# MLA attention and FP4 FFN on one core: transposes for the f32 context, its halves summed on VectorE, and gated rows quantized two tiles later in the tail

### What is the reference?

```python
h = layernorm(x)
c_q, c_kv = h @ W_DQ + b_DQ, h @ W_DKV + b_DKV            # 32 wide each
q = concat(c_q @ W_UQ + b_UQ, c_q @ W_QR + b_QR)          # 8 heads, 128 + 32
k = concat(c_kv @ W_UK + b_UK, h @ W_KR + b_KR)
v = c_kv @ W_UV + b_UV
x = x + softmax(q @ k.T / sqrt(160)) @ v @ W_O + b_O
g = layernorm(x)
gate, up = fp4(g) @ fp4(w_gate).T, fp4(g) @ fp4(w_up).T   # 352 wide
x = x + fp4(silu(gate) * up) @ fp4(w_down).T
```

### Which lines change?

The three f32 context tiles are turned by transposes into 128 columns each instead of products with `both_halves`, and VectorE adds their two halves (`whole_sum`) before it normalizes. The products with the values are dealt to other steps (`F_TILES`, `P_TILES`, `F_NEXT`). In a head's VectorE order, `move_context`, `variance2`, `normalize_whole`, `normalize_x2` and `q.divide` stand earlier and `up` later. In the tail, the hidden rows of tile i-2 instead of i-1 are quantized with tile i; gate and up stand after the store on VectorE and ahead of the next context's transposes on TensorE, and the loops have one more pass. `x2` keeps 8 tiles instead of 4.

```diff
@@ -96,16 +96,17 @@
     NRING = 6
     NSPLIT = 5
     SPLIT = NSPLIT * P - HALF
-    F_TILES = {4: (0, 3), 7: (3, 6)}
-    P_TILES = {5: (0, 2), 6: (2, 4)}
-    P_TILES_NEXT = {1: (4, 6), 2: (6, 8)}
+    F_TILES = {4: (0, 2), 6: (2, 5)}
+    P_TILES = {5: (0, 2), 7: (2, 4)}
+    P_TILES_NEXT = {0: (4, 6), 2: (6, 8)}
+    F_NEXT = 5
     WIDE = D + I
     FW = 2 * DC
     QK = 3 * DC + 2
     IK = [(k, min(P, I - k)) for k in range(0, I, P)]
     NIK = len(IK)
     NB_H = I // FP4_BLOCK
-    NX2 = 4
+    NX2 = NT
     PLEAD = NSTEP + 8
     W = DC + 1
     GROUPS = [(g, min(3, H - g)) for g in range(0, H, 3)]
@@ -154,7 +155,6 @@
         wdown_raw = sb("wdown_raw", [P, I])
 
 
-        both_halves = sb("both_halves", [P, W])
         absorb = sb("absorb", [P, 2, H, W], F32R)
         wvo = sb("wvo", [P, H * DC // P, D])
         bias_out = sb("bias_out", [P, D])
@@ -205,6 +205,7 @@
 
         prob_hi = prob[:, :, :].bitcast(BF16).rearrange("p r (n two) -> p r n two", two=2)[:, :, :, 1]
         ctx_sum = sb("ctx_sum", [P, NSPLIT, DC])
+        whole_sum = sb("whole_sum", [P, NT - NSPLIT, W])
         ctx_t = sb("ctx_t", [P, HALF - SPLIT])
         row_sum_inv = sb("row_sum_inv", [P, 2, NSPLIT])
         context = [sb(f"context{i}", [P, NT, H * DC]) for i in range(2)]
@@ -268,7 +269,7 @@
         split_used, whole_used = sem("split_used"), sem("whole_used")
         ctx_moved, ctx_turned = sem("ctx_moved"), sem("ctx_turned")
         values_used = [sem(f"values_used{i}") for i in range(2)]
-        chain_h = Chain(sem("chain_h"), 2)
+        chain_h = Chain(sem("chain_h"), 3)
 
         ctx_transposed, ctx_t_ready = sem("ctx_transposed"), sem("ctx_t_ready")
         attn_out, x2_ready = sem("attn_out"), sem("x2_ready")
@@ -283,7 +284,7 @@
 
 
         N_DOWN_W, N_UP_W, N_FFN_W = 10, 10, 5
-        N_CONSTS = 19
+        N_CONSTS = 16
 
         W_TURNED = 3 * DC + 2
 
@@ -763,15 +764,15 @@
                     copy_shift(0)
             all_batches(batch)
             copy_context_t((B - 1) * NT, TAIL[0])
-            for k in range(NT + 2):
+            for k in range(NT + 3):
                 i = (B - 1) * NT + k
                 if k < NT + 1:
                     copy_xq_t(i - 1, TAIL[2])
+                    tanh(i - 1, TAIL[3])
                 if k + 1 < NT:
                     copy_context_t(i + 1, TAIL[0])
-                if k < NT + 1:
-                    tanh(i - 1, TAIL[3])
-                copy_hq_t(i - 2, TAIL[5])
+                if k != 1:
+                    copy_hq_t(i - 2 if k == 0 else i - 3, TAIL[5])
 
 
         @block.vector
@@ -898,9 +899,10 @@
                 chain_h.n = 1
                 dve.wait_ge(ctx_turned, n + 1)
                 rest = NT - NSPLIT
-                acc = values_ps[1][:, 0:rest * FW].rearrange("p (s c) -> p s c", c=FW)
-                chain_h.link(nc.vector.reciprocal(row_sum_inv[:, 1, 0:rest], acc[:, :, DC]))
-                nc.vector.tensor_tensor(context[par][:, NSPLIT:NT, h * DC:(h + 1) * DC], acc[:, :, 0:DC],
+                halves = values_ps[1][:, 0:rest * P].rearrange("p (s k c) -> p s c k", s=rest, k=2)
+                chain_h.link(nc.vector.tensor_reduce(whole_sum[:, :, :], halves[:, :, 0:W, :], AX.X, ALU.add))
+                chain_h.link(nc.vector.reciprocal(row_sum_inv[:, 1, 0:rest], whole_sum[:, :, DC]))
+                nc.vector.tensor_tensor(context[par][:, NSPLIT:NT, h * DC:(h + 1) * DC], whole_sum[:, :, 0:DC],
                                         row_sum_inv[:, 1, 0:rest].unsqueeze(2).to_broadcast([P, rest, DC]),
                                         ALU.mult).then_inc(values_used[1], 1)
 
@@ -940,13 +942,13 @@
                 nc.vector.scalar_tensor_tensor(out=hidden, in0=gated[:, :], scalar=0.5, in1=up_ps[:, 0:I],
                                                op0=ALU.mult, op1=ALU.mult).then_inc(hidden_ready, 1)
 
-            def largest(i, q):
+            def largest(i, q, lag=1):
 
                 chain_q.begin(dve, i)
                 if q is not quantize_hidden:
                     dve.wait_ge(x2n_ready, i + 1)
                 if q is not quantize_x:
-                    dve.wait_ge(hidden_ready, i)
+                    dve.wait_ge(hidden_ready, i - lag + 1)
                 q.largest()
 
             def store_quantized(i, q):
@@ -1025,39 +1027,41 @@
                             cq_low(b + 1, nxt, 0, miscA)
                     if weights:
                         wquant.scales()
+                    if before:
+                        move_context(n - 1)
                     if s1:
                         chain_v.wait()
                         if last and h >= H - 1:
                             nc.vector.memset(pair_max[:, 0:NT], 0.0)
                     reduce_probe(3)
-                    if before:
-                        move_context(n - 1)
                     if s1:
                         aggregate2()
+                        variance2(i)
                     if not (last and h + 1 >= H):
                         split_maxima(n + 1, h + 1)
-                    if s1:
-                        variance2(i)
+                    if s2:
+                        gate(i - 1, STEADY[3])
                     if h == 0 and not last:
                         row_statistics(b + 1, 1)
                     if weights:
                         wquant.invert()
                     reduce_probe(4)
-                    if s2:
-                        gate(i - 1, STEADY[3])
-                        up(i - 1, STEADY[4])
                     if before:
                         normalize_whole(*before)
+                    if s2:
+                        up(i - 1, STEADY[4])
+                    if s1:
+                        normalize_x2(h, i)
                     if h == 0 and not last:
                         statistics(b + 1)
                     if weights:
                         wquant.divide()
                     reduce_probe(5)
                     if s1:
-                        normalize_x2(h, i)
                         largest(i, q)
                         q.scales()
                         q.invert()
+                        q.divide()
                     if weights:
                         wquant.exponents()
                     reduce_probe(6)
@@ -1071,7 +1075,6 @@
                         if h == 5:
                             split_values(b + 1, nxt, miscB)
                     if s1:
-                        q.divide()
                         q.exponents()
                         q.steps()
                     if weights:
@@ -1087,11 +1090,6 @@
                     if weights:
                         chain_s.mark(wquant.store())
 
-            nc.vector.memset(both_halves[:, :], 0.0).then_inc(consts_ready, 1)
-            dve.wait_ge(consts_ready, N_CONSTS - 2)
-            for k in range(2):
-                at = slice(k * FW, k * FW + W)
-                nc.vector.tensor_copy(both_halves[at, :], ident[at, at]).then_inc(consts_ready, 1)
             row_statistics(0, 0)
             row_statistics(0, 1)
             statistics(0)
@@ -1157,15 +1155,13 @@
             nc.vector.memset(pair_max[:, 0:NT], 0.0)
             aggregate2()
             variance2((B - 1) * NT)
-            for k in range(NT + 1):
+            for k in range(NT + 2):
                 i = (B - 1) * NT + k
                 s1, following = k < NT, k + 1 < NT
-                q = quantize_both if s1 else quantize_hidden
+                q = quantize_x if k == 0 else quantize_both if s1 else quantize_hidden
                 if s1:
                     normalize_x2(k, i)
-                gate(i - 1, TAIL[3])
-                up(i - 1, TAIL[4])
-                largest(i, q)
+                largest(i, q, 2)
                 if following:
                     front(k + 1)
                 q.scales()
@@ -1178,10 +1174,15 @@
                 q.divide()
                 q.exponents()
                 q.steps()
-                add_out((i - 2) // NT, (i - 2) % NT, i - 2, TAIL[6])
+                if k != 1:
+                    out_tile = i - 2 if k == 0 else i - 3
+                    add_out(out_tile // NT, out_tile % NT, out_tile, TAIL[6])
                 q.add()
                 q.subtract()
                 store_quantized(i, q)
+                if k < NT + 1:
+                    gate(i - 1, TAIL[3])
+                    up(i - 1, TAIL[4])
             add_out(B - 1, NT - 1, B * NT - 1, TAIL[6])
 
 
@@ -1300,7 +1301,7 @@
             def turn_values(n):
                 pe.wait_ge(ctx_moved, n + 1)
                 for k in range(NT - NSPLIT):
-                    last = mm(values_ps[1][:, k * FW:k * FW + W], ctx_t[:, k * P:(k + 1) * P], both_halves[:, :], start=True, stop=True)
+                    last = tr(values_ps[1][:, k * P:(k + 1) * P], ctx_t[:, k * P:(k + 1) * P], ident[:, :])
                 last.then_inc(ctx_turned, 1)
 
             def turn_context(b, j, par, dst):
@@ -1328,8 +1329,8 @@
```

(32 more changed lines are left out.)

### What does the profiler show before the change?

One profiled execution on the slowest core, in us unless ns is written; L12 is line 12 of the kernel. 1 busy time (PEld: TensorE's weight loads), 2 busy tenths in 40 slices (PEclk: granted clock), 3 DMA queues, 4 the chain that ended last, 5 costly groups with the idle time before them and its releaser, 6 DMA issues.

```text
span 1497.4 us, 32151 instructions
## 1 busy us (share of the span) xinstructions
PE 1341.1 (90%) x10401; PEld 869.8 (58%) x10401; DVE 1099.4 (73%) x2972; ACT 1022.3 (68%) x2147; POOL 942.2 (63%) x1695
## 2 busy tenths in 40 slices
PE   6589999999999999999999999999999999999655
PEld 4355565656666565656665666666665666666433
DVE  3266666777887778777887788777887788777665
ACT  3268778877778777876777677877777777776111
POOL 3056667766776667766776667766776677778210
PEclk7679999999999999999999999999999999999765
DMA  2210011101110111101110111101110111000000
GB/s 73 67 37 25 12 48 46 36 5 57 47 34 23 43 41 39 34 5 57 47 34 23 45 40 42 31 6 56 46 34 9 47 43 37 17 9 9 14 11 9
DMA packets 58653, 50.06 MB, mean 33 GB/s; under 512 B 15621, under 2 KB 43078, under 8 KB 58488
## 3 DMA queue, kind: packets, MB, share of 16 engines
q1 hardware_dynamic: 58488, 48.03, 11.4%
HBM read 10.04 MB, written 4.19 MB: 10 GB/s over the span
## 4 chain that ended last, share of the span: by engine, by line
PE 48%; DVE 32%; issue 10%; ACT 7%; POOL 2%; SPq 1%; DVEq 0%; ACTq 0%; DMA 0%; POOLq 0%
PE values_ps L1297 11%; DVE pair_max L866 9%; PE scores_ps L1269 9%; PE rowmax_ps L1252 7%; ACT above L625 4%; DVE wide_q L348 3%; DVE quant L323 3%; DVE quant L339 3%; PE miscA L1326 2%; DVE wide L940 2%; PE miscB L1329 2%; DVE quant L329 2%; DVE gated L934 2%; PE miscB L1316 2%; PE miscB L1309 1%
## 5 line engine op out<-in xcount | busy, mean ns | idle before, releaser
L567 POOL TENSOR_TENSOR prob_lo<-prob 128x256 f16<-128x256 f32 x1024 | 632.3, 638 | 441.4 <-ACT above L625 438.3
L675 ACT ACTIVATE prob<-scores_ps 128x512 f32<-128x512 f32 x1024 | 612.3, 601 | 213.0 <-PE scores_ps L1269 208.9
L866 DVE CUSTOM_DVE_ANT_0 pair_max<-rowmax_ps,above 128x512 f32<-128x512 f32 x512 | 351.9, 687 | 242.6 <-ACT above L625 231.9
L1269 PE MATMUL scores_ps<-cq,kk 100*128 100x512 f32 x1024 | 402.6, 466 | 13.1 <-ACT prob L675 12.3
L625 ACT ACTIVATE above<-rowmax_ps 128x512 f32<-128x512 f32 x512 | 304.5, 595 | 24.0 <-PE rowmax_ps L1252 21.8
L569 POOL TENSOR_TENSOR prob_lo<-prob 128x128 f16<-128x128 f32 x512 | 241.6, 472 | 4.5 <-ACT prob L675 4.5
L1269 PEld LDWEIGHTS scores_ps<-cq,kk 100*128 100x128 f32 x1024 | 172.9, 192 | 122.2 <-issue 54.1
L1297 PE MATMUL values_ps<-prob,c_full 128*64 128x384 f32 x1024 | 223.2, 515 | 16.2 <-DVE context L903 16.2
L1252 PE MATMUL rowmax_ps<-kk,cq 98*128 98x512 f32 x512 | 215.6, 421 | 21.6 <-DVE row_max L866 21.5
L1252 PE MATMUL rowmax_ps<-kk_diff,cq 98*128 98x512 f32 x512 | 208.3, 407 | 8.5 <-DMA kk_diff<-stage_hi 8.2
L1283 PE MATMUL values_ps<-cval,prob 128*128 128x65 f16 x2560 | 183.6, 194 | 7.7 <-POOL prob_lo L569 7.2
(11 more groups left out here) (207 smaller groups left out, 1798.0 us busy)
## 6 DMA issues: line engine op xcount, KB each, us to landing
kk<-stage_hi SPq DMA_DIRECT2D x128, 66.0 KB
kk<-stage_hi SPq DMA_DIRECT2D x128, 64.0 KB
kk<-stage_lo SPq DMA_DIRECT2D x128, 64.0 KB
kk_diff<-stage_hi SPq DMA_DIRECT2D x64, 66.0 KB
x_in<-in_L_attn_h_t_dram SPq DMA_DIRECT2D x8, 512.0 KB, 4.3
x_res<-in_L_attn_h_t_dram SPq DMA_DIRECT2D x64, 64.0 KB, 1.9
out_dram<-y SPq DMA_DIRECT2D x64, 64.0 KB
cq<-cq SPq DMA_DIRECT2D x8, 392.0 KB
```

Of the source, the lines that this page charges most:

```text
L567: pool.tensor_tensor(prob_lo[:, r, part], prob[:, r, part], prob_hi[:, r, part], ALU.subtract)
L675: nc.scalar.activation(prob[:, u % 2 * NRING + tile % NRING, :], scores_ps[u % 2][:, :], ACT.Exp).then_inc(prob_ready, 1)
L866: nc.vector.tensor_tensor_reduce(out=pair_max[:, :], in0=rowmax_ps[1][:, :], in1=above[:, j % 2, :], scale=1.0, scalar=LOWEST, op0=ALU.add ...
L1269: mm(to[:, :], kk[h][:, t * P:(t + 1) * P], cq[par][h % 2][:, cols(half)], start=True, stop=True)\
```

### What were the times without the change?

| | |
|---|---|
| time, median of 3 (lowest to highest) | 1498.83 us (1497.79 to 1498.96) |
| the profiled execution: time, span | 1499.34 us, 1497.4 us |
| busy: TensorE, VectorE, ScalarE, GpSimd | 1341.1, 1099.4, 1022.3, 942.2 us |
| TensorE busy, 640 to 1180 us | 507.3 of 540 us, clock 1.00 |
| one tail tile, 1414.80 to 1425.96 us: length | 11.16 us |
| busy in it: TensorE, VectorE, ScalarE | 6.62, 6.56, 1.63 us, clock 0.55 |

### What happened to the run time?

Run time went down by 4.0%.

| | before | after |
|---|---|---|
| time, median (lowest to highest) | 1498.89 us (1497.79 to 1498.98) | 1438.22 us (1437.84 to 1442.05) |
| ratio, 95% interval | | 0.9603 (0.9586 to 0.9619) |
| span of the profiled execution | 1497.4 us | 1436.2 us |
| start to the last whole context (head 64) | 1395.8 us | 1339.6 us |
| from there to the end (the tail) | 101.6 us | 96.6 us |

The change takes 60.7 us away, where 8 were forecast. The heads give 56.1 us, the tail 5.1. First the page's chain of work that ended last, by engine: before, then after.

The account below looks back on a forecast made before the run. The prediction took TensorE as nearly full in the 64 heads. Transposes (8 us) and waits (8 us) gave about -16 us, the tail about +8: together -8, 1491 us, range 1474 to 1504.

Parts of the forecast that it names:

- half of one wait: Heads: normalizing the context ahead of the up product lets TensorE go on sooner; half of 16.2 us counted, 8 us gained.
- The later split products give slack against GpSimd: Heads: value products dealt to later steps give TensorE slack against GpSimd; no size was given.
- The transposes were to give 0.1 to 0.2 us a head: Heads: transposes replace six passes turning the f32 context on TensorE; 64 x 0.12 = 8 us gained.
- Slower, if the new reduction costs VectorE what TensorE saves: Rival: new reduction and reordered probes cost VectorE TensorE's saving, only the tail's 8 us remain: 1507 us; chance slower 0.23.
- The tail was to lose 8 us: Tail, some 100 us: loop stays serial, down product ends later, last hidden rows need their own quantization; about +8 us.
- From the end of the store to the residual: Tail, each tile: the same pieces stay in series between these two points, still about 6.2 us.
- The predicted wait for the down product: Tail: down product ends 3.2 us behind the residual, output sum stands at 2.65; 0.5 us more in each of five tiles.
- The last pass for the hidden rows: Tail's end: the last hidden rows need a quantization of their own, about 5.5 us more.
- The first pass: Tail's start: the first pass of the loop is made some 0.5 us shorter.

### Why the prediction missed the size by seven times

The prediction said 1491 us, 8 less than before: 16 us gained in the 64 heads, 8 lost in the tail, the loop over the last batch's eight tiles. Measured were 1438.22 against 1498.89 us, ratio 0.9603 (0.9586 to 0.9619), outside its range of 1474 to 1504. In the traces the heads gained 56.1 us and the tail 5.1.

**The main cause.** In each head a part of the time was set by VectorE, which reduces the probes and quantizes the rows of the feed-forward part between them, while TensorE waited for the results. Of the chain of work that ended last, 32% lay on VectorE before and 13% after. Two reorderings shortened that part. With the new order of VectorE's work alone (context moved and normalized earlier, gate earlier, rows normalized and divided earlier, the up product later) the kernel took 1459.47 us against 1496.24, a ratio of 0.9752. With the products of values dealt to other steps alone, so that three tiles of them stand ahead of the transpose of the quantized rows, it took 1461.94 us, a ratio of 0.9758. VectorE's share of the chain was 22% and 17% in these two. Neither takes work from TensorE. Both together, with the new tail, took 1439.58 against 1496.19 us, 56.6 us less. Over 48 heads in the middle, where the granted clock is 1.00 in every trace, they gained 32.6 and 24.9 us alone and 45.3 together, out of 1005.9.

**The new order was priced by half of one wait, the 16.2 us for the context.** The step that failed was to read one wait of TensorE as the worth of the new order. TensorE's waits in the heads were 20.4 us for the quantized rows, 18.5 for the probe maxima and 16.2 for the context; the prediction took 8 us from the last and left the first two out. The first vanished, the second fell to 9.5, the third only to 15.1. And waits were less than the whole: with the products dealt anew alone, the waits for VectorE and GpSimd fell by 20.4 + 17.7 + 6.6 - 14.9 = 30 us, while the last context came 36 us earlier. About 3 of the other 6 us are the clock: in a trace with the heads of before, one clock dip in the first batch instead of two brought the last context 3.3 us earlier. With VectorE's new order alone the gap is wider: over the 48 heads the named waits fell by some 21 us and the time by 32.6. What the rest is, the waits do not name. The chain's share by engine, on the page of before, had given room for a gain of this size.

**The products dealt to other steps had no price.** "The later split products give slack against GpSimd" is all that the prediction says of them, and this step failed as well. The wait for GpSimd was 7.2 us and fell to 0.6 with that dealing alone, but the kernel became 36 us faster by it, since the waits for VectorE's quantized rows (20.4 us) and probe maxima (18.5 to 0.8) went.

**The transposes were to give 0.1 to 0.2 us a head.** The sum used 0.12 us; measured were 0.26 (0.59 us for the six passes, 0.33 for the three transposes, at the full clock). The sign of its effect was wrong. Alone the transposes and the sum of halves made the kernel slower, 1525.54 against 1496.24 us: the sum stood behind gate and up on the chain to TensorE's wait for the context, which grew from 16.2 to 66.8 us. With everything else of the change around them they are worth nothing that shows in the time (0.9603 with, 0.9617 without, intervals overlapping). In the heads they still cost: over the 48 heads at clock 1.00 the changed kernel took 965.2 us, and 960.6 with the products put back. Between these two traces this is covered by a clock dip in the first batch and a slower clock in the tail of the trace without them. The prediction was right that the kernel gets faster, but half of its gain in the heads stood on this term. So the gain is the order's, and the transposes, which the change is also named for, are no part of it. The Trainium skill, TensorE: Matmul & The Clock Gate, Part 4: PE-mode transpose, has about 275 ns for a 128 x 128 transpose of bf16 within a kernel; the f32 ones here took 271 ns each, pipelined to 0.33 us for three, so the trace agrees in size.

**Slower, if the new reduction costs VectorE what TensorE saves.** This rival described what the transposes and the sum did alone, and more than it said: 27 us slower by the ratio 1.0183. It did not arise in the whole change, because the context is normalized ahead of the up product there, which took most of this wait off: with the context moved and normalized earlier, and gate and the variance with it, the wait of 16.2 us was gone and the kernel took 1484.53 against 1496.19 us.

**The parts do not add.** The ratios of the four parts alone give +27 (transposes and sum), -37 (VectorE's order), -36 (products dealt anew) and -3 us (tail), together -49; measured were -59 in the ratio. The two reorderings overlap: with the tail they would give 76 and gave 57. Of the transposes' 27 us some 5 are left in their company.

**The tail was to lose 8 us.** It went from 101.6 to 96.6 us. The structure was read rightly: gate and up leave VectorE's part, and the loop stays serial, as the attention product moves behind them; VectorE idles 3.5 us for it. From the end of the store to the residual the prediction had 6.2 us; in the kernel with the tail alone changed it was 6.0 in a tile at the low clock. The predicted wait for the down product is there where the clock is low, 0.44 us against 0.5 forecast, with a tile of 11.25 us against 11.16 before (the prediction had 11.7). The last pass for the hidden rows took 5.2 us against 5.5. Two terms failed. The first pass, quantizing only 128 columns, ended 7.3 us behind the last context instead of 11.7, 4.3 us less, where the prediction had 0.5; a part of this is the clock too, as it ended 9.2 us behind in the two other kernels with this tail and 10.2 to 12.2 in the five traces with the old one. And the prediction kept the lower clock throughout: in the changed kernel it rises within each tile from the second on, the attention product takes 0.68 instead of 1.19 us, and six tiles take 61.5 instead of 66.7 us. The tail changed alone gave a ratio of 0.998 (0.9968 to 0.9992), and in the two other kernels with this tail it took 99.9 and 100.1 us at mean clocks of 0.66 and 0.64, where the changed kernel had 0.74 and the kernel before 0.59. But the old tail took 99.9 to 101.9 us in five traces (clock 0.59 to 0.66), 99.9 in one of them, so the traces leave no part of the 5 us firm. The runs of the tail alone do: 1 to 5 us faster. The rest went with the clock, and what sets it here was not tried.

**What stays open.** Of the order on VectorE, 12 of 37 us belong to the context's place, with gate and the variance moved too, by the medians (by 48 heads of the traces, 13.9 of 32.6); that the earlier normalization and division bring the rest was found by difference, not run alone. The products were dealt to other steps in one edit of five places, and which of them counts was not run apart. The clock dips in the first batch, some 6 of the 56 us, rest on single traces: the mean granted clock between 100 and 300 us was 0.97 before, 1.00 after and 0.98 in all six kernels tried, whatever part of the change they had. One of the six has the very heads of before and shows one dip less. Whether the order or chance removed the last one was not settled.

### What carries over to other kernels?

An engine that is busy for 90% need not be the bound: read the chain of waits by engine, and walk it through one period, before pricing a wait. If it runs through another engine for a third of the time, as through VectorE here, the order of VectorE's work, and independent products placed where TensorE waits for it, can be worth more than passes saved. Before adding an instruction to one engine to save passes on another, look at what stands between it and the next wait: the same transposes and sum cost 27 us behind gate and up, and some 5 us ahead of up.

Engines here keep the order in which they were given their work, so a ready instruction stands behind one that is not. VectorE stood 3.5 us for the attention product in the tail with its quantization ready behind it. The Trainium skill, PSUM — Partial Sum Buffer, Engine vs sequencer instructions, says the same of VectorE's queue, strict first in, first out; by it, and by the trace, the order in the program is a quantity to tune.

### What was not expected of the hardware?

TensorE's granted clock changed twice within each of the like tiles of the changed kernel's tail, from the third on, and was low where TensorE was busiest. Two stretches of one tile (us from start to end, length, then busy time of TensorE, its weight loads, VectorE, ScalarE and GpSimd, granted clock, DMA share, GB/s):

```profile
1369.20:1372.60 3.40, 2.85 (x7) 1.37 (x6) 0.55 (x1) 0.83 (x2) 0.00 (x0) 0.55 0.00 0
1372.60:1377.95 5.35, 1.86 (x13) 1.45 (x13) 4.49 (x14) 0.53 (x2) 1.07 (x1) 1.00 0.08 23
```

It was at 1.2 GHz while gate and up ran back to back, 2.85 of 3.40 us busy, and at 2.4 GHz through the rest, most of it idle: it rose behind the busy stretch and fell as the next began. Over six tiles the mean was 0.78, against 0.60 over the same tiles before. In the kernel with the tail alone changed, tiles of the same instructions took 10.2 us so and 11.25 us where the clock stayed low.
